# Attention maxima subtracted in eight extra contraction rows instead of eight matmuls

## What was changed

The stacks get eight rows, 96 to 103, one per head; the rotary rows of unit 0 move behind them. In the key stacks these rows hold a 1 in the columns of their own head and 0 elsewhere, written once. The query stacks hold the negated maxima there. For each step TensorE turns the maxima (121 x 32 to 32 x 121) with one matmul into bank 0, VectorE copies them to SBUF in bf16 and then copies them into the columns of all eight heads. `scores_by_key` contracts over the rows with the maxima; `score_max` leaves them out in the expert units, and in unit 0 finds zeros there, which are written anew before each group.

```diff
-STACK_R = STACK + len(PAIRS) * DR
+STACK_M = STACK + H
+STACK_R = STACK_M + len(PAIRS) * DR
...
     def score_max(q, unit, b, step):
...
-        pe.wait_ge(max_done.sem, max_done.at(q, step))
+        pe.wait_ge(maxT_out.sem, maxT_out.at(q, step))
...
     def scores_by_key(q, unit, b, step):
-        par, mla, n = parity(unit), unit == 0, rows_of(unit)
+        par, mla, n = parity(unit), unit == 0, rows_of(unit, True)
         pe.wait_ge(exp_done.sem, exp_done.at(q, step))
+        pe.wait_ge(max_rows.sem, max_rows.at(q, step + 1))
...
+        m.then_inc(b_done.sem, 1)
-    def subtract_max(q, unit, b, step):
+    def turn_max(q, unit, b, step):
         pe.wait_ge(max_done.sem, max_done.at(q, step + 1))
-        for h in range(H):
-            m = pe.matmul(psum[0:T, 2 + h // HG, (h % HG) * T:(h % HG + 1) * T],
-                          neg_max[b % 2][0:T, h:h + 1].to_broadcast([T, T]), ident_b[0:T, 0:T],
-                          start=False, stop=True, skip_group_check=True)
-        m.then_inc(b_done.sem, 1)
+        pe.matmul(psum[STACK:128, 0, 0:T], neg_max[b % 2][0:T, :], ident_b[0:T, 0:T], start=True, stop=True,
+                  skip_group_check=True).then_inc(maxT_done.sem, 1)
...
     for i, (qq, unit, b, step) in enumerate(steps):      # TensorE
         if i + 1 < len(steps):
             score_max(*steps[i + 1])
         scores_by_key(qq, unit, b, step)
-        subtract_max(qq, unit, b, step)
...
         if i:
             weigh(*steps[i - 1])
+        if i + 1 < len(steps):
+            turn_max(*steps[i + 1])
         more(unit - 1 if unit else E, b)
...
+    def max_out(q, unit, b, step):                       # VectorE
+        dve.wait_ge(maxT_done.sem, maxT_done.at(q, step + 1))
+        dve.wait_ge(max_rows.sem, max_rows.at(q, step - 1))
+        dve.tensor_copy(neg_max_t[b % 2][STACK:STACK_M, :], psum[STACK:STACK_M, 0, 0:T]).then_inc(maxT_out.sem, 1)
+        dve.wait_ge(maxT_out.sem, maxT_out.at(q, step + 1))
+        if unit == 0 and b == 0:
+            dve.wait_ge(rows_clear.sem, rows_clear.at(q, 1))
+        rows = q_stack[parity(unit)][STACK:STACK_M, :].rearrange("p (h c) -> p h c", h=H)
+        dve.tensor_copy(rows[:, :, b * T:(b + 1) * T],
+                        neg_max_t[b % 2][STACK:STACK_M, :].rearrange("p (o t) -> p o t", o=1).to_broadcast(
+                            [H, H, T])).then_inc(max_rows.sem, 1)
...
     for i, (qq, unit, b, step) in enumerate(steps):      # VectorE
         if 0 < i < len(steps) - 1:
             row_max(*steps[i + 1])
+        if i + 1 < len(steps):
+            max_out(*steps[i + 1])
         if i:
             norm_ctx(*steps[i - 1])
         more(unit - 1 if unit else E, b)
```

More of the change, by code:

```diff
@@ L148, in build_program @@
         ones = sb("ones", 3 * DH)
-        neg_max = [sb("neg_max0", H, BF16), sb("neg_max1", H, BF16)]
+        neg_max = [sb("neg_max0", HP, BF16), sb("neg_max1", HP, BF16)]
+        neg_max_t = [sb("neg_max_t0", T, BF16), sb("neg_max_t1", T, BF16)]
         h1T = sb("h1T", FC * C)
@@ L179, in build_program @@
         (conv_consts, mla_consts, expert_consts, ffn_consts, zeroed, setup_dve,
-         setup_pe, setup_rs, bias_done, half_done, half_sent) = (
+         setup_pe, setup_rs, bias_done, half_done, half_sent, unit_rows) = (
             ctx.enter_context(nc.semaphore(n))
             for n in ("conv_consts", "mla_consts", "expert_consts", "ffn_consts", "zeroed", "setup_dve", "setup_pe",
-                      "setup_rs", "bias_done", "half_done", "half_sent"))
+                      "setup_rs", "bias_done", "half_done", "half_sent", "unit_rows"))
         s_conv, s_relu, s_bnst = ([Signal(f"{n}{i}") for i in range(SETS)] for n in ("s_conv", "s_relu", "s_bnst"))
@@ L217, in build_program @@
         a_done, max_done, b_done, exp_done, av_done = signals("a_done max_done b_done exp_done av_done", STEPS)
+        maxT_done, maxT_out, max_rows = signals("maxT_done maxT_out max_rows", STEPS)
+        rows_clear = Signal("rows_clear")
         log_done, rec_done, norm_done = signals("log_done rec_done norm_done", STEPS // 2)
@@ L268, in qk_bias, with rows_of @@
             return col["zero"] if unit == 0 else ecol(("bq", "bk")[side], unit - 1)
-        def rows_of(unit):
-            return STACK_R if unit == 0 else STACK
+        def rows_of(unit, with_max):
+            return STACK_R if unit == 0 else STACK_M if with_max else STACK
         def steps_before(unit):
@@ L359, in stack_rotary @@
                             if pair[side] == part:
-                                sp.dma_start(stack[STACK + i:STACK_R:len(PAIRS), :],
+                                sp.dma_start(stack[STACK_M + i:STACK_R:len(PAIRS), :],
                                              r_part[part][side * HP:side * HP + ROPE, :]).then_inc(rotary_in.sem, 16)
@@ L429, in score_max @@
             def score_max(q, unit, b, step):
-                par, mla, n = parity(unit), unit == 0, rows_of(unit)
+                par, mla, n = parity(unit), unit == 0, rows_of(unit, False)
                 if b == 0:
@@ L436, in score_max @@
                         pe.wait_ge(rotary_in.sem, rotary_in.at(q, rotary_in.n))
-                pe.wait_ge(max_done.sem, max_done.at(q, step))
+                        pe.wait_ge(rows_clear.sem, rows_clear.at(q, 1))
+                pe.wait_ge(maxT_out.sem, maxT_out.at(q, step))
                 for h in range(H):
@@ L449, in scores_by_key @@
             def scores_by_key(q, unit, b, step):
-                par, mla, n = parity(unit), unit == 0, rows_of(unit)
+                par, mla, n = parity(unit), unit == 0, rows_of(unit, True)
                 pe.wait_ge(exp_done.sem, exp_done.at(q, step))
+                pe.wait_ge(max_rows.sem, max_rows.at(q, step + 1))
                 for h in range(H):
-                    pe.matmul(psum[0:T, 2 + h // HG, (h % HG) * T:(h % HG + 1) * T], head(k_stack[par], h, b, n),
+                    m = pe.matmul(psum[0:T, 2 + h // HG, (h % HG) * T:(h % HG + 1) * T], head(k_stack[par], h, b, n),
                               head(q_stack[par], h, b, n), start=h % HG == 0, stop=True, skip_group_check=True)
@@ L457, in scores_by_key @@
                     for half in range(2):
-                        pe.matmul(psum[0:T, 2 + half, 0:C], ident_b[0:T, 0:T],
-                                  causal_b[0:T, T:2 * T].rearrange("p (o k) -> p o k", o=1).to_broadcast([T, HG, T]),
-                                  start=False, stop=True, skip_group_check=True)
-            def subtract_max(q, unit, b, step):
-                pe.wait_ge(max_done.sem, max_done.at(q, step + 1))
-                for h in range(H):
-                    m = pe.matmul(psum[0:T, 2 + h // HG, (h % HG) * T:(h % HG + 1) * T],
-                                  neg_max[b % 2][0:T, h:h + 1].to_broadcast([T, T]), ident_b[0:T, 0:T],
-                                  start=False, stop=True, skip_group_check=True)
-                m.then_inc(b_done.sem, 1)
+                        m = pe.matmul(psum[0:T, 2 + half, 0:C], ident_b[0:T, 0:T],
+                                      causal_b[0:T, T:2 * T].rearrange("p (o k) -> p o k", o=1).to_broadcast([T, HG, T]),
+                                      start=False, stop=True, skip_group_check=True)
+                m.then_inc(b_done.sem, 1)
+            def turn_max(q, unit, b, step):
+                pe.wait_ge(max_done.sem, max_done.at(q, step + 1))
+                pe.matmul(psum[STACK:128, 0, 0:T], neg_max[b % 2][0:T, :], ident_b[0:T, 0:T], start=True, stop=True,
+                          skip_group_check=True).then_inc(maxT_done.sem, 1)
             def weigh(q, unit, b, step):
@@ L601, in first @@
                 score_max(0, 0, 0, 0)
+                turn_max(0, 0, 0, 0)
                 for b in range(G):
+                    if b + 1 < G:
+                        score_max(0, 0, b + 1, b + 1)
                     if b == 0:
@@ L605, in first @@
                     scores_by_key(0, 0, b, b)
-                    if b + 1 < G:
-                        score_max(0, 0, b + 1, b + 1)
-                    subtract_max(0, 0, b, b)
                     if b:
                         weigh(0, 0, b - 1, b - 1)
+                    if b + 1 < G:
+                        turn_max(0, 0, b + 1, b + 1)
                 weigh(0, 0, G - 1, G - 1)
@@ L622, in first @@
                 score_max(0, 1, 0, G)
+                turn_max(0, 1, 0, G)
                 pe.wait_ge(q_top.sem, q_top.at(0, 3))
@@ L768, in turn @@
                 pe.wait_ge(x1T_done.sem, x1T_done.at(q, 1))
-                pe.wait_ge(max_done.sem, max_done.at(n if ahead else q, G if ahead else STEPS))
+                pe.wait_ge(maxT_out.sem, maxT_out.at(n if ahead else q, G if ahead else STEPS))
                 pe.wait_ge(exp_done.sem, exp_done.at(n if ahead else q, G if ahead else STEPS))
@@ L795, in turn @@
                 tail(E - 1)
+                if ahead:
+                    turn_max(n, 1, 0, G)
             all_turns(pe, first, turn)
```

(23 more changed lines are left out.)

## What the kernel has to compute

```python
scores = jnp.einsum('bhqd,bhkd->bhqk', q, k) * scale
scores = jnp.where(mask, scores, jnp.finfo(scores.dtype).min)   # unit 0 only
attn = jax.nn.softmax(scores, axis=-1)
out = jnp.einsum('bhqk,bhkd->bhqd', attn, v)
```

## Baseline

| | |
|---|---|
| median of 3 runs | 966.78 us (965.8 to 971.01) |
| profiled execution: time, span | 958.22 us, 956.4 us |
| TensorE busy | 862.2 us, 90% |
| VectorE busy | 562.8 us, 59% |
| ScalarE busy | 517.1 us, 54% |
| GpSimd busy | 290.5 us, 30% |

### Its profile

One profiled execution on the slowest core, in us unless ns is written; L12 is line 12 of the kernel. 1 busy time (PEld: TensorE's weight loads), 2 busy tenths in 40 slices (PEclk: granted clock), 3 DMA queues, 4 the chain that ended last, 5 costly groups with the idle time before them and its releaser, 6 DMA issues.

```text
span 956.4 us, 25087 instructions; the slowest of 8 cores (949.9 to 956.4 us)
## 1 busy us (share of the span) xinstructions
PE 862.2 (90%) x9992; PEld 608.6 (64%) x9992; DVE 562.8 (59%) x1625; ACT 517.1 (54%) x814; POOL 290.5 (30%) x355
## 2 busy tenths in 40 slices
PE   6976676999999999899999999999999998988896
PEld 2432555787786558787875467787855587777443
DVE  2443223766663677776645687767546767656256
ACT  2432135666645566666654666676465666654442
POOL 0002002454420244544311354545112443532011
PEclk9995577999999999999999999999999999999899
DMA  5793104424320033333400224242200424240000
GB/s 134 186 301 108 33 6 121 114 78 116 79 69 2 16 100 85 97 95 78 122 2 1 74 64 127 76 115 71 66 1 16 110 75 114 78 116 13 1 0 11
DMA packets 70795, 73.35 MB, mean 77 GB/s; under 512 B 8199, under 2 KB 67607, under 8 KB 70423
## 3 DMA queue, kind: packets, MB, share of 16 engines
q1 hardware_dynamic: 70391, 71.61, 28.4%
q10 hardware_dynamic: 288, 0.14, 0.1%
HBM read 16.45 MB, written 0.99 MB: 18 GB/s over the span
## 4 chain that ended last, share of the span: by engine, by line
PE 70%; DVE 10%; SPq 9%; issue 5%; ACT 3%; DMA 2%; POOL 1%; POOLq 0%; DVEq 0%; ACTq 0%
PE psum L732 11%; PE psum L783 10%; PE psum L487 8%; PE psum L515 6%; PE psum L404 6%; PE psum L439 6%; SPq L347 5%; PE psum L454 5%; PE psum L466 5%; DVE z_tok L1081 4%; PE psum L496 3%; SPq L360 3%; DVE neg_max L1092 2%; PE psum L528 2%; PE psum L562 2%
## 5 line engine op out<-in xcount | busy, mean ns | idle before, releaser
L821 ACT ACTIVATE probs<-psum 121x968 f32<-121x968 f32 x144 | 141.2, 981 | 145.6 <-PE psum L466 145.4
L1092 DVE TENSOR_REDUCE neg_max<-psum 121x8 bf16<-121x968 f32 x144 | 167.4, 1162 | 54.5 <-PE psum L439 33.4
L1390 POOL TENSOR_TENSOR rstd<-veps,minus_half 121x4 f32<-121x4 f32 x64 | 64.6, 1009 | 295.3 <-DVE veps L1076 295.3
L1004 ACT ACTIVATE h1T<-psum,ecols 128x484 f32<-128x484 f32 x128 | 84.1, 664 | 88.6 <-PE psum L732 84.2
L732 PE MATMUL psum<-x1T,w 128*128 128x484 f32 x256 | 125.4, 580 | 0.0
L783 PE MATMUL psum<-h1T,w 128*128 128x484 f32 x256 | 123.6, 569 | 0.0
L439 PEld LDWEIGHTS psum<-k_stack,q_stack 96*121 96x121 bf16 (+1 forms) x1152 | 83.3, 139 | 56.0 <-issue 26.6
L439 PE MATMUL psum<-k_stack,q_stack 96*121 96x121 bf16 (+1 forms) x1152 | 92.7, 225 | 27.2 <-DVE neg_max L1092 12.9
L454 PE MATMUL psum<-q_stack,k_stack 96*121 96x121 bf16 (+1 forms) x1152 | 90.1, 222 | 1.6 <-ACT probs L821 1.1
L487 PE MATMUL psum<-probs,v_one 121*32 121x121 f32 x2304 | 90.1, 274 | 0.9 <-issue 0.3
L466 PE MATMUL psum<-ident_b,neg_max 121*121 121x121 bf16 x1152 | 89.1, 221 | 0.4 <-DVE neg_max L1092 0.4
(11 more groups left out here) (141 smaller groups left out, 1340.9 us busy)
## 6 DMA issues: line engine op xcount, KB each, us to landing
q_stack<-q_part SPq DMA_DIRECT2D x216, 121.0 KB, 2.4
k_stack<-k_part SPq DMA_DIRECT2D x216, 121.0 KB, 2.4
x1T<-in_x SPq DMA_DIRECT2D x16, 468.8 KB, 4.8
w<-in_w SPq DMA_DIRECT2D x2, 2048.0 KB, 15.3
out<-acc SPq DMA_DIRECT2D x3, 242.0 KB
wo<-in_wo SPq DMA_DIRECT2D x1, 512.0 KB, 5.4
bo_rows<-in_bo_rows SPq DMA_DIRECT2D x1, 512.0 KB, 7.0
wq<-in_wq SPq DMA_DIRECT2D x1, 512.0 KB, 6.0
```

The lines of the kernel that those rows point to most:

```text
L821: act.activation(probs[b % 2][0:T, :].rearrange("p (a c) -> p a c", a=2), psum[0:T, 2:4, 0:C], ACT.Exp, scale=MLA_SCALE if unit == 0 else ...
L1004: act.activation(h1T[:, c * C:(c + 1) * C], bank(c), ACT.Gelu, bias=ecol(f"bf1_{c}", e)).then_inc(gelu1_done.sem, 1)
L1092: dve.tensor_reduce(neg_max[b % 2][0:T, :].rearrange("p (a h) -> p a h", a=2), psum[0:T, 0:2, 0:C].rearrange("p a (h k) -> p a h k", h=HG) ...
L1390: pool.tensor_tensor(dst[0:T, 0:m], src[0:T, 0:m], minus_half[0:T, 0:m], ALU.pow).then_inc(rstd_sig.sem, 1)
```

## Measured

The edit cost 10.0% of the run time.

The kernel after took 1064.58 us (median of 4 runs, 1061.87 to 1067.8) against 967.17 us before: the ratio is 1.1001 with a 95% interval of 1.0957 to 1.1046. The profiled execution took 1065.3 us, its span is 1063.5 us. Ratios leave disturbed runs out, and each experiment is set against runs of the kernel before on its own chip, so ratios are to be compared and not medians.

What follows compares the result with a forecast made beforehand. TensorE was taken as the limit before, VectorE after: 2.8 us of work, 1.0 of copies and 0.3 of hand-offs make 4.1 us per step against 3.8; 144 steps cost 43 to 58 us more, giving 1015 us, between 970 and 1072.

Steps and rivals of the forecast that it cites:

- VectorE in the chain: In each attention step, VectorE, in order, becomes the limit at 4.1 us against 3.8 before; key-side scores await its second copy.
- The copies: VectorE's two added copies per step: turned maxima out of PSUM, 0.2 to 0.25 us; spread over 968 elements, 0.75 to 1.05 us.
- The loss forecast, 43 to 58 us: Over all 144 steps, 0.3 to 0.4 us more per step costs 43 to 58 us.
- standing still: VectorE idles between row maximum and first copy while TensorE turns the maxima: 0.3 us per step for both hand-offs.
- The saving: On TensorE, eight matmuls fewer per step (0.61 us), one turning matmul back (0.1 us): 72 us over 144 steps if TensorE-limited.
- the opposite case of 938 us: Spreading copy at about 0.35 us: VectorE needs 3.6 us per step, 0.2 us less per step; faster by over 0.5%: chance 0.15.

## Review

### Why the prediction was right in kind and too small by half

The forecast was slower, 1015 us, and the kernel took 1064.58 us; the loss is 97 us where 48 us were expected.

**The main cause.** The change makes TensorE wait for a step's row maximum one piece of work earlier than before, and hangs two copies of VectorE behind that maximum in front of the next scores. In two of the four steps of a unit (one expert's attention) the row maximum comes late, because VectorE first runs the expert's norm; there the chain now runs through VectorE, and TensorE waited 80.8 us in 74 waits in front of the matmul that turns the maxima. The parts were measured apart, in the kernel before with all its matmuls kept: the early wait alone, without any new work, gave 1.043 times the time before, two copies of the same kind alone 1.047, both together 1.086. The change as a whole gave 1.100.

**VectorE in the chain: right.** The prediction said that VectorE would set the pace and that the key-side scores would wait for it. VectorE's share of the chain that ended last rose from 10% to 25% of the span, and in a unit of 17.38 us after the change, 8.1 us of the chain lie on VectorE and its hand-offs with TensorE waiting. The reason given was not quite the right one: VectorE is not full, at 122.21 us busy of 161.61 us in the second attention, and TensorE waited mostly at the turning matmul (80.8 us) and not at the key-side scores (4.7 us).

**The copies: right, slightly dear.** Predicted 0.2 to 0.25 us for the copy out of PSUM and 0.75 to 1.05 us for the spread, measured 0.294 us and 0.508 us on average; the sum 0.80 us against 1.0 us. The loss forecast, 43 to 58 us, happens to be what copies alone brought: 1006.44 us against 961.84 us, 45 us, but with copies of 1.085 us a step, so this match is partly luck.

**The step that failed: standing still was put at 0.3 us a step.** The sum compared averages, 2.8 + 1.0 + 0.3 = 4.1 us of VectorE against 3.8 us of a step, and had no term for the earlier deadline of the maximum. Measured in the second attention, a step took 161.61 / 36 = 4.5 us: VectorE was busy for 122.21 / 36 = 3.4 us of it, less than the 3.8 us predicted with the copies, and idle for (161.61 - 122.21) / 36 = 1.1 us, not 0.3 us. Of this, 15.9 / 36 = 0.44 us stood in front of the first copy, for the turn, and 14.4 / 36 = 0.40 us in front of the row maximum, for scores that came late. The early wait alone cost 1001.89 - 961.84 = 40 us in a run in which VectorE had nothing more to do. An average cannot show it: in two steps of a unit from the middle of the attention TensorE does not wait for the maximum, in the other two it waits about 0.7 and 1.7 us.

**The saving: hardly worth anything.** The 72 us that would have gone if TensorE had stayed the limit were rightly not counted in full, but the opposite case of 938 us rested on a part of them. They were also too many: the turning matmul was put at 0.1 us and took 0.24 us, so that the exchange was worth 54.5 us of TensorE's work. With eight matmuls put back into every step of the kernel after, 91.9 us of work, the ratio was 1.0946 against 1.1001, the same within the intervals. That work came out of two places. In the profiled runs TensorE's busy time rose only from 886.6 to 910.9 us, 24 us, as the other matmuls ran faster (granted clock of the second attention 0.97 against 0.86), and its idle time fell from 176.9 to 1065.0 - 910.9 = 154.1 us, 23 us. So 68 of the 91.9 us were paid by the clock and 23 us by shorter waits.

**The clock: a consequence, and a part of the loss.** In the kernel after the clock falls to 1.2 GHz for short stretches. Ahead of the unit that begins at 445.89 us TensorE had stood still for 1.7 us; in the unit, the granted clock (third number from the end) was 0.50 from 448 to 450 us, and one weighing took 1.77 us that took 0.97 us later, at 1.00:

```profile
448.00:450.00 2.00, 2.00 (x34) 1.59 (x27) 1.59 (x5) 1.18 (x2) 1.01 (x1) 0.50 0.62 166
...
452.10:463.27 11.17, 8.71 (x166) 7.66 (x165) 9.70 (x22) 6.62 (x11) 7.19 (x9) 1.00 0.16 43
```

That unit had 0.90 on average and took 17.38 us. A unit of the next group, with the same 224 matmuls and as much work of VectorE (14.86 us and 14.85 us), had 1.00 throughout:

```profile
673.12:689.85 16.73, 13.52 (x224) 11.06 (x224) 14.85 (x41) 9.91 (x16) 8.19 (x10) 1.00 0.31 83
```

Before the change a unit took 15.73 us. So of the 1.65 us that the unit of 17.38 us lost, 1.0 us is there at the full clock too, where the longer chain through VectorE is what is left; 0.65 us came with the lower clock. With the eight matmuls put back a unit took 17.17 us at 1.00, so that at equal clock the removal of 2.4 us of work gave 0.4 us, less than the lower clock took in the unit of 17.38 us. Over the whole kernel TensorE's other matmuls were busy for 852.0 us instead of 773.1 us, 79 us more, against the 54.5 us that the exchange saved. Useless work put into the waits raised the clock of the cores from 0.89 to 0.93 and left the ratio at 1.097, but a part of that work lay on the chain, so this run does not say what the clock cost. That the clock is not the main cause is shown with all matmuls kept: at a clock of 0.91 to 0.94, against 0.96 before, the early wait and the copies gave 1.086. The Trainium skill, in "TensorE: Matmul & The Clock Gate", section "What's actually happening", says that the throttled state is the default and that activity releases it. The trace agrees: with 288 matmuls more in the second attention the granted clock was 0.97 instead of 0.86.

What stays open: how much of the last 1.4 points between 1.086 and 1.100 is the hand-off through the turn, how much the clock and how much noise, and what the change's own copies, cheaper than those of the run with copies alone, would cost by themselves.

### What to carry to other kernels

Before work is taken off the busiest engine, ask which wait the replacement moves forward: a result that was needed at the end of a piece of work, and is then needed at its beginning, can cost as much as work that is added (here 40 us for a wait alone, 45 us for two copies alone). Add up the chain for each kind of step and not an average over steps, as the late steps pay and the early ones give nothing back. And put the removed work back as idle work once: if the time does not change, the waits and the granted clock of the two runs show what took the saving (here 23 us and 68 us of 91.9 us).

### What the runs showed of the hardware

The same VectorE copy mostly took 1.7 to 4.3 times as long when GpSimd was in an operation as it began. The cast of 8 x 242 elements in the run with copies alone took 0.28 us by itself and 1.20 us beside GpSimd, and the copy behind it rose from 0.41 to 1.20 us; first VectorE's timeline, then GpSimd's:

```profile
450.70 1.20 DVE L1099 CAST turned<-wo 8x242 bf16<-8x242 f32 x1
451.94 1.20 DVE L1103 COPY spread<-turned 8x968 bf16<-8x968 bf16 x1
```

```profile
450.65 1.10 POOL L308 TENSOR_TENSOR q_part<-q_left,q_part 128x484 bf16<-128x484 f32 x1
451.71 1.14 POOL L308 TENSOR_TENSOR k_part<-k_left,k_part 128x484 bf16<-128x484 f32 x1
```

Each of the two ends 0.1 to 0.3 us after GpSimd's operation beside it. In the kernel after, the spread took 0.41 us by itself and mostly 0.70 to 0.72 us when GpSimd was at work as it began, while the copy out of PSUM stayed at 0.293 to 0.296 us in all 144 cases. The Trainium skill, in "SBUF — State Buffer", section "Who interferes with whom", says that copies and casts of VectorE in a two-port mode and GpSimd exclude each other for a whole instruction; the trace agrees, with 1.20 us against 0.28 us.

The prediction's estimate of the spread, 0.75 to 1.05 us, was worked out from f32 operations; the bf16 copy of 968 elements took 0.41 us undisturbed, 0.42 ns per element.
